# Second attention: the value projection of both head groups moved into the routing stage, and weight splits moved into the layer norm

### What is the reference?

```python
xn = _layernorm(x, axis=-1)
x = x + _L1_attn_ref(xn, Wq, Wk, Wv, Wo, lam) + _L1_ffn_ref(xn, Wr, ..., Wse)
# _L1_attn_ref: 16 heads of 128, 4 key and value heads (512 columns of Wk and of Wv)
k = (x @ Wk).reshape(B, S, N_KV, HEAD_DIM).transpose(0, 2, 1, 3)
v = (x @ Wv).reshape(B, S, N_KV, HEAD_DIM).transpose(0, 2, 1, 3)
k = _apply_rope(k, cos, sin)
# _L1_ffn_ref:
probs = jax.nn.softmax(x @ Wr, axis=-1)
topw, topi = jax.lax.top_k(probs, K)
out = shared.at[tok].add(y_pair)
```

### What does the change do?

Routing takes over the whole value projection. For each of 16 tiles of 128 tokens (`values(n)`) it multiplies with the tokens stationary and all 512 columns of Wv moving, so that the result has tokens as rows: 6 tiles before the counting matmuls, 10 behind them. ACT copies the first 256 columns to SBUF (`v`) and the other 256 to a half of a row buffer (`row`), from where a transfer stores them in DRAM (`v_dram`) for the second group. The loads and splits of the router's weights and of Wv move into the layer norm, on SP, ACT and POOL; the load of Wk for the first group moves into routing. The projecting blocks keep the keys alone. The second group's Wk is loaded while the first group's heads run, and its values are read from DRAM in its projecting block.

```diff
 # layer_norm, second call
+            def _(sp):
+                sp.dma_start(wr[:, :, 0:E], ins["L1_ffn_Wr"]...).then_inc(router_in, 16)
...
+                sp.dma_start(wv[:, :, :], ins["L1_attn_Wv"]...).then_inc(H["kw"], 16)
+            def _(pool):
+                pool.memset(wrh[:, :, :].bitcast(F32), 0.0).then_inc(router_high, 1)
+                pool.memset(wrl[:, :, :].bitcast(F32), 0.0).then_inc(router_high, 1)
...
+                pool.tensor_tensor(wvl[:, :, :], wv[:, :, :], wvh[:, :, :].bitcast(F32), ALU.subtract).then_inc(H["klo"], 1)
             act.activation(sd[:, 1, :], sd[:, 0, :], ACT.Sqrt).then_inc(sd_done, 1)
...
+                act.activation(wrh[:, :, 0:E + 1], wr[:, :, :], ACT.Copy).then_inc(router_high, 1)
+                act.activation(wvh[:, :, :], wv[:, :, :], ACT.Copy).then_inc(H["khi"], 1)
 # route
+                sp.dma_start(r["w"][:, :, :], ins["L1_attn_Wk"]...[:, :, 0:2 * P]).then_inc(H["kw"], 16)
+                for n in range(NT):
+                    sp.wait_ge(H["vtaken"], CREDIT + n + 1)
+                    sp.dma_start(env["v_dram"][n * P:(n + 1) * P, :], v_away[:, n % 2, :]).then_inc(
+                        H["wraw" if n % 2 else "woraw"], 16)
+                def values(n):
+                    pe.wait_ge(H["vtaken"], CREDIT + n - 3)
+                    for k in range(KD):
+                        for part, (x, w) in enumerate(((xh, wvh), (xh, wvl), (xl, wvh))):
+                            mm = pe.matmul(bank[:, n % 4, :], x[:, k, n * P:(n + 1) * P], w[:, k, :],
+                                           start=(k == 0 and part == 0), stop=(k == KD - 1 and part == 2))
+                    mm.then_inc(H["vrows"], 1)
...
+                pe.wait_ge(H["klo"], CREDIT + 1)
+                for n in range(6):
+                    values(n)
                 pe.wait_ge(cnt, 1)
                 pe.matmul(bank[:, 6, :], env["before"], mask[:, :, :], start=True, stop=True).then_inc(lg, 1)
                 pe.matmul(bank[:, 7, :], env["ones"], mask[:, :, :], start=True, stop=True).then_inc(lg, 1)
+                for n in range(6, NT):
+                    values(n)
...
+                def take(n):
+                    act.wait_ge(H["vrows"], CREDIT + n + 1)
+                    act.wait_ge(H["wraw" if n % 2 else "woraw"], CREDIT + 16 * (n // 2))
+                    act.activation(v[:, n, :], bank[:, n % 4, 0:2 * P], ACT.Copy)
+                    act.activation(v_away[:, n % 2, :], bank[:, n % 4, 2 * P:4 * P], ACT.Copy).then_inc(H["vtaken"], 1)
 # project_keys_values
-        for part, name in enumerate(("L1_attn_Wk", "L1_attn_Wv")):
...
+        if g == 0:
+            sp.dma_start(rope[:, :, :], ...)
+            sp.dma_start(lam[:, :], ...)
+            for half in ("woraw", "wraw"):
+                sp.wait_ge(S[half], CREDIT + 16 * NT // 2)
+        else:
+            sp.dma_start(v[:, :, :], env["v_dram"].rearrange("(n p) d -> p n d", p=P)).then_inc(S["kw"], 16)
+            sp.wait_ge(S["kw"], CREDIT + 64)
-        for n, (part, c) in enumerate(STEPS):
+        for c in range(NC):
...
-            if part and c:
-                rows(c - 1)
-        rows(NC - 1)
 # attention1_heads
+        if g == 0:
+            sp.wait_ge(S["wolo"], CREDIT + PAIRS)
+            sp.dma_start(raw[:, :, :], ins["L1_attn_Wk"]...[:, :, 2 * P:4 * P]).then_inc(S["kw"], 16)
+            sp.wait_ge(S["kw"], CREDIT + 48)
```

More of the change, by code:

```diff
@@ L102, in build @@
     xn_dram = nc.dram_tensor("xn_dram", [T, D], F32).ap()
+    v_dram = nc.dram_tensor("v_dram", [T, 2 * P], F32).ap()
     w2_dram = nc.dram_tensor("w2_dram", [P, F0 // P, D], F32).ap()
@@ L121, in build @@
         env = dict(nc=nc, ins=ins, out=out, sb=sb, sem=sem, bank=bank, X=X, ident=ident, had=had,
-                   band=band, before=before, ones=ones, consts=consts, misc=misc, xe=xe_dram, ye=ye_dram, qk=qk_dram, w2=w2_dram, xn=xn_dram)
+                   band=band, before=before, ones=ones, consts=consts, misc=misc, xe=xe_dram, ye=ye_dram, qk=qk_dram, w2=w2_dram, xn=xn_dram, v_dram=v_dram)
         env.update({kind: {n: sem(f"{kind}_{n}") for n in names.split()} for kind, names in SIGNALS.items()})
@@ L132, in build, with layer_norm @@
                      gshared=sb(moe, "gshared", [P, NT]))
[L133 to L137, removed]
+            with ExitStack() as heads:
+                r.update(v=sb(heads, "v1", [P, NT, 2 * P]), w=sb(heads, "w1", [P, KD, 2 * P]), row=sb(heads, "row", [P, D]))
+                with ExitStack() as rows:
+                    r["xn"] = sb(rows, "xn_rows", [P, NT, D])
+                    r.update(wr=sb(rows, "wr", [P, KD, E + 1]), wrh=sb(rows, "wr_hi", [P, KD, P], F32R),
+                             wrl=sb(rows, "wr_lo", [P, KD, P], F32R), wv=sb(rows, "wv", [P, KD, 4 * P]),
+                             wvh=sb(rows, "wv_hi", [P, KD, 4 * P], F32R), wvl=sb(rows, "wv_lo", [P, KD, 4 * P], F32R))
+                    layer_norm(env, "1", rows=r["xn"], r=r)
+                    route(env, r)
+                attention1(env, r)
             feed_forward1(env, r)
-def layer_norm(env, tag, first=False, rows=None):
+def layer_norm(env, tag, first=False, rows=None, r=None):
     nc, X, bank, ident = env["nc"], env["X"], env["bank"], env["ident"]
@@ L181, in _ @@
                     sp.dma_start(X[:, c * n:(c + 1) * n, :], src[:, c * n:(c + 1) * n, :]).then_inc(x_loaded[c], 16)
+        if rows is not None:
+            wr, wrh, wrl, wv, wvh, wvl = (r[k] for k in ("wr", "wrh", "wrl", "wv", "wvh", "wvl"))
+            H, ins = env["h1"], env["ins"]
+            router_in, router_high = r["router_in"], r["router_high"] = env["sem"]("r_in"), env["sem"]("r_high")
+            @block.sync
+            def _(sp):
+                sp.dma_start(wr[:, :, 0:E], ins["L1_ffn_Wr"].rearrange("(k p) n -> p k n", p=P)).then_inc(router_in, 16)
+                sp.dma_start(wr[:, :, E:], ins["L1_ffn_Wse"].rearrange("(k p) n -> p k n", p=P),
+                             allow_slow_non_contiguous=True).then_inc(router_in, 16)
+                sp.dma_start(wv[:, :, :], ins["L1_attn_Wv"].rearrange("(k p) n -> p k n", p=P)).then_inc(H["kw"], 16)
+            @block.gpsimd
+            def _(pool):
+                pool.memset(wrh[:, :, :].bitcast(F32), 0.0).then_inc(router_high, 1)
+                pool.memset(wrl[:, :, :].bitcast(F32), 0.0).then_inc(router_high, 1)
+                pool.wait_ge(router_high, 3)
+                pool.tensor_tensor(wrl[:, :, 0:E + 1], wr[:, :, :], wrh[:, :, 0:E + 1].bitcast(F32), ALU.subtract).then_inc(
+                    router_high, 1)
+                pool.wait_ge(H["khi"], CREDIT + 1)
+                pool.tensor_tensor(wvl[:, :, :], wv[:, :, :], wvh[:, :, :].bitcast(F32), ALU.subtract).then_inc(H["klo"], 1)
         def low_part(dve, n):
@@ L229, in _ @@
             act.activation(sd[:, 1, :], sd[:, 0, :], ACT.Sqrt).then_inc(sd_done, 1)
+            if rows is not None:
+                act.wait_ge(router_in, 32)
+                act.wait_ge(router_high, 2)
+                act.activation(wrh[:, :, 0:E + 1], wr[:, :, :], ACT.Copy).then_inc(router_high, 1)
+                act.wait_ge(H["kw"], CREDIT + 16)
+                act.activation(wvh[:, :, :], wv[:, :, :], ACT.Copy).then_inc(H["khi"], 1)
             for n in range(NT):
@@ L928, in route @@
     W = E + 1
-    split, kept = sem("r_split"), sem("r_kept")
+    H, kept = env["h1"], sem("r_kept")
+    wrh, wrl, wvh, wvl, v, v_away = (r[k] for k in ("wrh", "wrl", "wvh", "wvl", "v", "row"))
+    v_away = v_away[:, :].rearrange("p (a n) -> p a n", a=2)
     loaded, lgT, lgT_s, lg, lg_s, cnt, chain, ex = (sem("r_" + n) for n in
@@ L932, in route @@
     with ExitStack() as ctx:
-        wr = sb(ctx, "wr", [P, KD, W])
-        wrh, wrl = sb(ctx, "wr_hi", [P, KD, P], F32R), sb(ctx, "wr_lo", [P, KD, P], F32R)
-        logT = sb(ctx, "logT", [W, T])
+        logT = r["wv"][0:W, :, :].rearrange("p k n -> p (k n)")
         log = sb(ctx, "log", [P, NT, W])
@@ L952, in _ @@
             def _(sp):
-                sp.dma_start(wr[:, :, 0:E], ins["L1_ffn_Wr"].rearrange("(k p) n -> p k n", p=P)).then_inc(loaded, 16)
-                sp.dma_start(wr[:, :, E:W], ins["L1_ffn_Wse"].rearrange("(k p) n -> p k n", p=P),
-                             allow_slow_non_contiguous=True).then_inc(loaded, 16)
                 sp.dma_start(iota[:, :, :], env["consts"]["expert"].rearrange("p (n e) -> p n e", e=E)).then_inc(loaded, 16)
                 sp.dma_start(env["xn"].rearrange("(n p) d -> p n d", p=P), r["xn"][:, :, :]).then_inc(kept, 16)
-                sp.wait_ge(loaded, 48)
+                sp.dma_start(r["w"][:, :, :], ins["L1_attn_Wk"].rearrange("(k p) n -> p k n", p=P)[:, :, 0:2 * P]).then_inc(
+                    H["kw"], 16)
+                for n in range(NT):
+                    sp.wait_ge(H["vtaken"], CREDIT + n + 1)
+                    sp.dma_start(env["v_dram"][n * P:(n + 1) * P, :], v_away[:, n % 2, :]).then_inc(
```

(64 more changed lines are left out.)

### What did one profiled run look like?

How to read it: one execution, slowest core, us unless ns; L and a number is a source line. 1 busy time by engine, 2 the same in 40 slices (tenths; PEclk the granted TensorE clock), 3 DMA queues, 4 the chain that set the end, 5 groups by cost and what they waited for, 6 DMA issues and landing times. The chain is left out here.

```text
span 2796.6 us, 35996 instructions
## 1 busy us (share of the span) xinstructions
PE 2533.4 (91%) x12276; PEld 1716.9 (61%) x12276; DVE 1766.9 (63%) x4122; ACT 1078.9 (39%) x2543; POOL 1017.2 (36%) x752
## 2 busy tenths in 40 slices
PE   5889989898779999999477999987999979999998
PEld 2334434343258888888355777665777755567886
DVE  4657757575335555555646999845999933335886
ACT  2125535353422333222205777714777731111111
POOL 2217757585811111110005667603444420001542
PEclk9969999999989999999789999999999999999999
DMA  7371212110020000000102100000000068883201
GB/s 252 134 169 24 54 23 54 23 39 16 16 91 16 20 26 15 15 1 1 65 31 72 50 24 28 13 16 28 12 9 16 1 214 309 300 291 100 63 24 60
DMA packets 163494, 189.43 MB, mean 68 GB/s; under 512 B 51726, under 2 KB 111118, under 8 KB 162944
## 3 DMA queue, kind: packets, MB, share of 16 engines
q1 hardware_dynamic: 151808, 174.70, 20.1%
q0 software_dynamic: 11520, 12.64, 1.4%
HBM read 159.85 MB, written 52.43 MB: 76 GB/s over the span
## 5 line engine op out<-in xcount | busy, mean ns | idle before, releaser
L587 DVE TENSOR_REDUCE mx<-bank 128x1 f32<-128x512 f32 x512 | 326.6, 679 | 123.4 <-PE bank L494 119.1
L434 POOL TENSOR_TENSOR probs<-probs 128x1024 f32<-128x1024 f32 x128 | 301.3, 2373 | 212.0 <-PE bank L517 184.2
L645 ACT ACTIVATE probs<-bank 128x1024 f32<-128x1024 f32 x256 | 250.2, 1022 | 273.4 <-PE bank L507 273.3
L1449 POOL TENSOR_SCALAR mix<-mix,sm 128x256 f32<-128x256 f32 (+1 forms) x256 | 232.7, 920 | 174.7 <-DVE sm L1346 174.1
L1389 ACT ACTIVATE ms<-ms,sm 128x256 f32<-128x256 f32 (+1 forms) x512 | 247.6, 486 | 93.2 <-DVE sm L1317 92.2
L494 PE MATMUL bank<-k_parts,q_parts 96*128 96x512 f32 x512 | 217.1, 475 | 10.1 <-DVE mx L587 4.6
L494 PEld LDWEIGHTS bank<-k_parts,q_parts 96*128 96x128 f32 x512 | 93.6, 195 | 171.5 <-DVE mx L587 139.1
L821 POOL TENSOR_TENSOR up_lo<-up_raw,up_hi 128x1024 fp32r<-128x1024 f32 x16 | 46.2, 2908 | 401.1 <-ACT up_hi L811 401.1
L1317 DVE CUSTOM_DVE_ANT_0 ms<-bank,misc 128x256 f32<-128x256 f32 (+1 forms) x512 | 184.8, 399 | 2.4
L507 PE MATMUL bank<-q_parts,k_parts 97*128 97x512 f32 x512 | 148.1, 405 | 15.1 <-ACT probs L645 9.0
L891 DVE TENSOR_TENSOR hid<-bank,sg 128x512 f32<-128x512 f32 x64 | 44.3, 692 | 180.1 <-ACT sg L841 180.1
(11 more groups left out here) (215 smaller groups left out, 5883.1 us busy)
## 6 DMA issues: line engine op xcount, KB each, us to landing
ewg<-in_L_ffn_Wg_dram SPq DMA_DIRECT2D x32, 704.0 KB, 6.9
ewu<-in_L_ffn_Wu_dram SPq DMA_DIRECT2D x32, 704.0 KB, 8.1
ewd<-in_L_ffn_Wd_dram SPq DMA_DIRECT2D x32, 512.0 KB, 5.1
q_parts<-qk_dram SPq DMA_DIRECT2D x48, 256.0 KB, 4.5
up_raw<-in_L_ffn_W_dram SPq DMA_DIRECT2D x16, 512.0 KB, 4.1
ewd<-in_L_ffn_Wd_dram SPq DMA_DIRECT2D x32, 192.0 KB, 5.4
qk_dram<-qk_hi SPq DMA_DIRECT2D x4, 1280.0 KB, 5.2
qk_dram<-qk_lo SPq DMA_DIRECT2D x4, 1280.0 KB, 7.2
```

Source lines behind the costliest of these rows:

```text
L434: pool.tensor_tensor(probs[:, even, half, :], probs[:, even, half, :], probs[:, odd, half, :], ALU.add).then_inc(S["paired"], 1)
L587: dve.reduce_max(mx[:, U % 2, q, h:h + 1], bank[:, h, :], AX.X).then_inc(S["max"], 1)
L645: act.activation(probs[:, s % BUFS, 2 * x:2 * x + 2, :], bank[:, 2 + 2 * x:4 + 2 * x, :], ACT.Exp, scale=scale).then_inc(S["exps"], 1)
L1449: pool.tensor_scalar(mix[:, p % 2, h, 0:w], mix[:, p % 2, h, 0:w], sm[:, p % 3, 8 + h:9 + h], None, ALU.mult).then_inc(S["probs"], 1)
```

### How fast was the old version?

| what | value |
|---|---|
| time, median of 3 runs | 2799.17 us |
| the profiled execution's own time | 2798.8 us |
| its span in the trace | 2796.6 us |
| PE busy | 2533.4 us (91% of the span) |
| DVE busy | 1766.9 us (63%) |
| ACT busy | 1078.9 us (39%) |
| POOL busy | 1017.2 us (36%) |

### Did it help?

Faster: a run takes 1.3% less time than it did.

The changed kernel takes 2761.65 us, the median of 4 runs (2759.54 to 2762.34); the kernel before takes 2799.22 us beside it. The ratio is 0.9865, with a 95% interval from 0.9852 to 0.9877: 37.6 us are gone. The profiled execution after took 2759.54 us, with a span of 2757.8 us.

A forecast was written before the change was run, and what follows sets the result against it. Blocks run one after another, so shortening one shortens the span, with PE the engine to fill. Second group 28 us plus first group 19 us make 47, less 2 for layer norm and small waits: 2754 us, range 2746 to 2767.

The forecast's parts named there:

- the matrix engine idles about 6.5, 10.7 and 15 us in routing: Routing before: PE idles 6.5 us before the router, 10.66 before the counting matmuls, and from about 1396 to near 1411 us.
- value tiles of 2.8 us each: Routing on PE: sixteen value tiles of 12 matmuls take 45 us, at 0.235 us a matmul.
- forecast: near 1408: Routing: DVE's chain waits behind six value tiles, then ends near 1408 us, hidden behind the other ten.
- the second group's block gets 28 us shorter: Second projecting block: the value part, 24.4 us, and the load of Wk, about 3.7 us, go; 28 us.
- routing and the first block together get about 19 us shorter: Routing through first projecting block: PE's new path ends near 1452 us, where the block ended at 1471.1; 19 us.
- router from about 1362.8 us with a clock still high, 11.2 us: Start of PE's path in routing: the router begins about 1362.8 us at high clock and takes 11.2 us.
- the allowance of 2 us: Taken off the gain: 2 us for the layer norm's extra ACT and POOL work beside DVE, and small waits.
- 22.4: First projecting block: the keys take 22.4 us on PE, before a last rotation of 4 us.
- The strongest way to slower: Routing: stores queue behind the 4 MB store; tiles take 7.2 us instead of 2.8, 70 us more, 2824 us; slower 0.03.

### Why was the prediction right in direction and 7.7 us too low?

The prediction was 2754 us, with a range from 2746 to 2767; the changed kernel took 2761.65.

The main cause of the outcome is that the projection of the values now fills time in which the matrix engine used to wait for the vector engine's chain of routing steps. With the same 16 value tiles put behind that chain, all else as in the change, the kernel took 2788.21 us instead of 2761.65: 26.6 of the 37.6 us gained hang on this place alone (24.9 with each kernel set against its own runs of the kernel before). The other part is early loads: with the router's weights loaded and split in the layer norm and both loads of Wk moved ahead, but the values left where they were, the kernel took 2787.46 instead of 2800.88 us, 13.4 us. The two were measured on different kernels and add up to 38 to 40 us, not exactly to the whole. The kernel with the tiles behind the chain, which has these early loads too, was no faster than the one with early loads alone. So the new form of the projection, without turns, shows no gain by itself, with the layer norm's 3 us that came with it counted in.

- The prediction said that the matrix engine idles about 6.5, 10.7 and 15 us in routing, and that value tiles of 2.8 us each fill the last two. That was right: the tiles ahead of the counting matmuls took 2.8 us each, no idle time is left between the router and the last tile, and the vector engine's chain ended at 1412.8 us (forecast: near 1408), 14 us ahead of the matrix engine. Put behind the chain, the same tiles brought the idle times back, at 10.75 and 14.22 us.
- It said that the second group's block gets 28 us shorter, by its value part and the load of Wk. It got 29.6 us shorter (58.9 to 29.3), and 1.6 of that are luck. After 3.4 us of waiting the clock was still high there and stayed so, where the block before had begun at the low one. In the two other kernels with the same block it fell after a few matmuls, and the block took 30.9 us, the 28 less that were forecast.
- It said that routing and the first block together get about 19 us shorter; they got 13.0 (108.6 to 95.6). Two terms were too small: "router from about 1362.8 us with a clock still high, 11.2 us", and the allowance of 2 us "for the layer norm, where ACT and POOL get extra work beside DVE, and for small waits". The layer norm grew by 3.0 us, since POOL's 4.51 us subtraction for Wv kept one 0.54 us operation of the vector engine from ending for 3.43 us, and the matrix engine stood still behind it for 3 us. The router took 14.2 us (1364.61 to 1378.82): its first 14 matmuls ran at the low clock, at a distance of 0.43 instead of 0.235 us, about 2.7 us more. With that subtraction made in routing instead, the layer norm took 30.1 instead of 33.0 us, the router began at the high clock, and the kernel took 2756.90 us. In the four profiles with split weights in the layer norm the stall and the router's low clock go together; why is open, since the clock had been high again between them, from 1360 to 1363 us.
- The prediction took the first block's keys at the high clock too, "22.4"; after 4 us of waiting the first dozen matmuls ran at the low clock (1430.64 to 1435.80), about 2.3 us. This was read from the trace and not tried.
- The strongest way to slower, value tiles paced by two store buffers behind the 4 MB store, did not come: the 4 MB store had landed by about 1379.8 us, before the first of the others went out at 1383.71, these 128 KB stores landed after a median of 1.7 us, and ACT's copies followed each other every 2.8 us, at PE's pace, but for one step of 4.5 us around the counting matmuls.
- What is left: the first group's heads take 1.2 to 1.4 us longer in every kernel that loads the second Wk in them (367.1 to 367.3 against 365.9), and the profiled execution, at 2759.54 us, is the fastest of four, 2.1 us below their median. Neither was followed up.

The Trainium skill, "SBUF — State Buffer", section "Who interferes with whom", says that VectorE and GpSimd share one pair of ports as an exclusive lock: a `tensor_scalar` in a two-port mode that is issued second stands still until the GpSimd instruction ends, while a VectorE instruction with at most one SBUF input, outside these modes, does not contend. The trace agrees: the vector engine's normalising operation that took 3.43 us, a `tensor_scalar`, ended 0.3 us after POOL's subtraction, and the subtraction that DVE ran from PSUM at 1345.53, also inside POOL's, kept its 0.69 us. In which mode DVE ran the operation that took 3.43 us no run here shows.

### What carries over to other kernels?

Look for a stage in which one engine walks a chain of small dependent steps while the bottleneck engine waits, and for independent work of that engine in a later stage; moving it there is worth about the idle time, here 25 us, as long as the chain still ends first. A helper's work that is moved into an idle engine is free only if it does not touch what the busy engine uses: put POOL's long operations over SBUF where DVE has nothing to do. A stall of a few microseconds on PE can cost more than its own length: here 3 us of it went with a low clock in matmuls 15 us later, 2.8 us more in routing.

### What did the runs show of the hardware?

- POOL's subtraction of 128 x 2048 in f32 (4.51 us) kept DVE's 0.54 us operation from ending for 3.43 us in one kernel and 3.42 us in another; without POOL beside it the same operation took 0.54 us.
- The clock that PE is granted after a short wait is not told by the wait's length: after 1.68 us ahead of the router it was 0.50 in the two kernels with the stall in the layer norm, and 1.00 in the two without; after about 3.4 us ahead of the second group's keys it was 1.00 in the changed kernel, and after 3.9 us ahead of the first group's keys it was 0.50 in the same kernel. In the three kernels of the experiments it fell at the second group's keys only after the work had begun again: with early loads alone, two matmuls of these keys came at the high clock, after 3.40 us of waiting, and the next eight at the low one.
- The changed kernel's runs spread over 2.8 us, and those of the kernel before, beside them, over 0.7 us; beside the experiments the kernel before spread over 6.3 us.
